# Five score banks at the start, two smaller routing groups at the end, and shared chunks moved behind the expert tiles

## The edit

The first 26 heads' scores rotate over five banks, the three score banks and the two banks of the transposed scores, which nothing else uses until the third step. The last four batches are routed as two groups of two: the first of the two groups is linked between the last pieces of attention and chunk 1, the last one where the group of four was. Nine shared chunks ahead of the tiles become seven, and the late sums are placed anew: three that came at the very end now come behind the last chunk but one. The order of the table's parts on VectorE is as before.

```diff
...
 TILE = 512
-PRE = 9
+PRE = 7
 EPS = 1e-5
...
     GQ = U * QB
-    GROUPS = B // U
+
+    FIRST_OF = list(range(0, B - U, U)) + [B - U, B - U // 2]
+    GROUPS = len(FIRST_OF)
+    IN_STEPS = GROUPS - 2
+
+    def batches(g):
+        return range(FIRST_OF[g], FIRST_OF[g + 1] if g + 1 < GROUPS else B)
+
+    def group_of(b):
+        return [b in batches(g) for g in range(GROUPS)].index(True)
+
+    def width(g):
+        return len(batches(g)) * QB
+
     LINKS = 30
...
-    LATE = [PRE - 2, PRE - 1] + [PRE + n for n in range(POST)]
+    LATE = list(range(WHOLE, CHUNKS))
...
-    LATE_BEHIND = {3: (0,), 4: (1, 2), 5: (3,), 6: (4, 5)}
-    AT_LAST = (6, 7, 8)
+    LATE_BEHIND = {3: (0,), 4: (1, 2), 5: (3,), 6: (4, 5), 7: (6, 7, 8)}
+    AT_LAST = ()
...
     S_BANK = [h % 3 for h in range(H - 1)] + [1]
-    S_AGO = [next(n for n in range(1, H) if S_BANK[h - n] == S_BANK[h]) for h in range(H)]
+
+    ALONE = 10
+
+    def score_bank(b, h):
+        return (H * b + h) % 5 if H * b + h < H + ALONE else S_BANK[h]
+
+    def maxima_before(b, h):
+        n = H * b + h
+        return next((m + 1 for m in range(n - 1, max(-1, n - H), -1) if score_bank(m // H, m % H) == score_bank(b, h)), 0)
...
         ps_shared = bank("ps_shared")
-        ps_s = [s_bank[n][:, :].rearrange("p (q t) -> p q t", q=QB) for n in range(3)]
+        ps_s = [a[:, :].rearrange("p (q t) -> p q t", q=QB) for a in s_bank + st_bank]
         ps_st = [st_bank[n][:, :].rearrange("p (q t) -> p q t", q=QB) for n in range(2)]
...
                     wait(pe, stacked[b % 2], STACKED * (b // 2 + 1))
-                wait(pe, max_done, H * b + h + 1 - S_AGO[h])
+                wait(pe, max_done, maxima_before(b, h))
...
                 part = slice(h % 2 * HALF, h % 2 * HALF + KR)
-                done = pe.matmul(ps_s[S_BANK[h]][:, q, :], q_stack[part, b % U, h // 2, q * P:(q + 1) * P],
+                done = pe.matmul(ps_s[score_bank(b, h)][:, q, :], q_stack[part, b % U, h // 2, q * P:(q + 1) * P],
                                  k_stack[part, b % U, h // 2, :], start=True, stop=True, skip_group_check=True)
...
                         pe.wait_ge(rows_filled[0], 1)
+                        pe.wait_ge(max_done, H + ALONE)
                     wait(pe, m_stacked[b % 2], 32 * (b // 2 + 1))
...
                     wait(pe, o_ready, OG * B)
+                if t > DRAIN:
+                    wait(pe, counts_kept, GROUPS - 1)
                 for q in range(QB):
...
                 wait(pe, route_links, LINKS * g + 17)
-                if g == GROUPS - 1:
-                    wait(pe, logits_kept, B)
-                pe.matmul(ps_before, earlier[:, :], chosen[:, :, :], start=True, stop=False, skip_group_check=True)
-                for n in range(1, GQ):
-                    pe.matmul(ps_before[:, n:GQ, :], ones_bf[:, :], chosen[:, 0:GQ - n, :], start=False,
-                              stop=n == GQ - 1, skip_group_check=True)
-                for n in range(GQ):
-                    last = pe.matmul(ps_all, ones_bf[:, :], chosen[:, n, :], start=n == 0, stop=n == GQ - 1,
+                if g >= IN_STEPS:
+                    wait(pe, logits_kept, B - GROUPS + 1 + g)
+                w = width(g)
+                pe.matmul(ps_before[:, 0:w, :], earlier[:, :], chosen[:, 0:w, :], start=True, stop=False,
+                          skip_group_check=True)
+                for n in range(1, w):
+                    pe.matmul(ps_before[:, n:w, :], ones_bf[:, :], chosen[:, 0:w - n, :], start=False,
+                              stop=n == w - 1, skip_group_check=True)
+                for n in range(w):
+                    last = pe.matmul(ps_all, ones_bf[:, :], chosen[:, n, :], start=n == 0, stop=n == w - 1,
                                      skip_group_check=True)
...
             route(t)
-            down(1)
+            for q in range(Q):
+                down_piece(1, q)
+                if q == 1:
+                    count(GROUPS - 2)
             xn2T_use(t + 1)
...
             o_copy(B - 1, OG - 1)
+            exp_logits(GROUPS - 2)
             square_piece(1, 0)
...
             high(2)
+            counts_copy(GROUPS - 2)
             xn2T_copy(t + 1)
...
                     (stats_out if n == "stats" else mean_variance_out)(B - 2)
+            def links(g, first, last):
+                for n in range(first, last):
+                    link(g, n)
+
+            links(g - 1, 0, 7)
             rectify_piece(1, 0)
...
             normalise(B - 1)
+            links(g - 1, 7, 10)
             rectify_piece(1, 2)
+            links(g - 1, 10, 12)
             rectify_piece(1, 3)
...
             mean_variance_out(B - 1)
+            links(g - 1, 12, 17)
             low(2)
+            links(g - 1, 17, LINKS)
             finish(1)
...
             table_of_tiles()
-            rectify(6)
-            low(7)
-            finish(5)
-            for b in range(7, ALL):
+            for b in range(6, ALL):
                 rectify(b)
```

More of the change, by code:

```diff
@@ L444, in build @@
         LATE_SLOT.update({n: n + 4 for n in range(2, 25)})
-        EVEN = GROUPS - 3
+        EVEN = IN_STEPS - 2
         def scatters_at(t):
@@ L456, in links_at @@
             found = []
-            for g in range(GROUPS - 1):
+            for g in range(IN_STEPS):
                 s = (t - (U * g + 2 * U)) * H + h
-                slots = LAST_SLOT if g == GROUPS - 2 else EVEN_SLOT if g < EVEN else LATE_SLOT
+                slots = LAST_SLOT if g == IN_STEPS - 1 else EVEN_SLOT if g < EVEN else LATE_SLOT
                 found += [(g, n) for n in sorted(slots) if slots[n] == s]
@@ L464, in exp_at @@
             g = t // U - 2
-            return g if t % U == 0 and 0 <= g < GROUPS - 1 and h == (1 if g == GROUPS - 2 else 4) else None
+            return g if t % U == 0 and 0 <= g < IN_STEPS and h == (1 if g == IN_STEPS - 1 else 4) else None
         def count_at(t, h):
@@ L470, in count_at @@
             if t == DRAIN - 2:
-                return GROUPS - 2
-            for g in range(GROUPS - 2):
+                return IN_STEPS - 1
+            for g in range(IN_STEPS - 1):
                 if t == U * g + 2 * U + (2 if g < EVEN else 1):
@@ L486, in group_scattered @@
         def group_scattered(eng, g):
-            for j in range(U):
-                batch_scattered(eng, U * g + j)
+            for b in batches(g) if g >= 0 else ():
+                batch_scattered(eng, b)
         def scattered_all(eng):
@@ L699, in scatter @@
                 wait(pool, xn2_ready, b + 1)
-                wait(pool, route_links, LINKS * (b // U + 1) - 1)
+                g = group_of(b)
+                wait(pool, route_links, LINKS * (g + 1) - 1)
                 for q in range(QB):
                     for r in range(TOP_K):
-                        at = b % U * QB + q
+                        at = (b - FIRST_OF[g]) * QB + q
                         pool.indirect_dma_start(out=slot_rows, out_offset=bass.IndirectOffsetOnAxis(
-                            choice_row[:, b // U % 2, r, at:at + 1], 0), in_=rows[:, b % RR, q, :],
+                            choice_row[:, g % 2, r, at:at + 1], 0), in_=rows[:, b % RR, q, :],
                             in_offset=None).then_inc(scattered[b % RR], 16)
@@ L1128, in logits_copy @@
                 wait(act, logits_done, b + 1)
-                if b % U == 0:
-                    wait(act, route_links, LINKS * (b // U - 1) + 2)
-                at = b % U * QB
+                g = group_of(b)
+                if b == FIRST_OF[g]:
+                    wait(act, route_links, LINKS * (g - 1) + 2)
+                at = (b - FIRST_OF[g]) * QB
                 act.activation(logits[:, at:at + QB, :], ps_logits, ACT.Copy).then_inc(logits_kept, 1)
@@ L1140, in exp_logits @@
                 wait(act, route_links, LINKS * g + 2)
-                act.activation(prob[:, :, :], prob[:, :, :], ACT.Exp).then_inc(logits_exp, 1)
+                act.activation(prob[:, 0:width(g), :], prob[:, 0:width(g), :], ACT.Exp).then_inc(logits_exp, 1)
             def concT_copy(t):
@@ L1331, in row_max @@
                 wait(dve, scores_done, H * b + h + 1)
-                dve.tensor_reduce(neg_max[:, b % 2, :, h], ps_s[S_BANK[h]][:, :, :], AX.X, ALU.max,
+                dve.tensor_reduce(neg_max[:, b % 2, :, h], ps_s[score_bank(b, h)][:, :, :], AX.X, ALU.max,
                                   negate=True).then_inc(max_done, 1)
@@ L1374, in link @@
                 wait(dve, route_links, LINKS * g + n)
-                marks_of = rows[:, g * U % RR:g * U % RR + U, :, D:ROW]
+                w = width(g)
+                marks_of = rows[:, FIRST_OF[g] % RR:FIRST_OF[g] % RR + w // QB, :, D:ROW]
                 if n == 0:
-                    wait(dve, logits_kept, U * (g + 1))
-                    last = dve.tensor_reduce(one_number[:, :, 0], logits[:, :, :], AX.X, ALU.max)
+                    wait(dve, logits_kept, batches(g)[-1] + 1)
```

(58 more changed lines are left out.)

## What the kernel has to compute

```python
x = x + attention(layernorm(x))            # 16 heads of depth 8, softmax over 256 keys, wo and bo
flat = layernorm(x).reshape(T, D)          # T = 8192, D = 128
probs = softmax(flat @ router_w.T)         # 8 experts
topk_p, topk_i = top_k(probs, 2)
topk_w = topk_p / maximum(topk_p.sum(-1), 1e-9)
combine[row, topk_i] += topk_w
for e in range(8):                         # mlp: square(relu(x @ w_fc.T)) @ w_proj.T, d_ff = 512
    out = out + mlp(flat, w_fc[e], w_proj[e]) * combine[:, e:e + 1]
x = x + out + mlp(flat, shared_fc, shared_proj)
```

## The kernel as it stood

| | before |
|---|---|
| median of 3 runs | 854.59 us (854.4 to 855.07) |
| profiled execution, its time | 854.48 us |
| profiled execution, span | 852.4 us |
| PE busy | 814.2 us (96%) |
| DVE busy | 724.2 us (85%) |
| ACT busy | 555.8 us (65%) |
| POOL busy | 477.4 us (56%) |

### One profiled run, no edit

How to read it: one execution, slowest core, us unless ns; L and a number is a source line. 1 busy time by engine, 2 the same in 40 slices (tenths; PEclk the granted TensorE clock), 3 DMA queues, 4 the chain that set the end, 5 groups by cost and what they waited for, 6 DMA issues and landing times.

```text
span 852.4 us, 22266 instructions
## 1 busy us (share of the span) xinstructions
PE 814.2 (96%) x7570; PEld 550.2 (65%) x7570; DVE 724.2 (85%) x1814; ACT 555.8 (65%) x1158; POOL 477.4 (56%) x591
## 2 busy tenths in 40 slices
PE   3879999999999999999999999999999999999997
PEld 2334545454544555555544567899989999999996
DVE  7878999999999999999999648877687777777788
ACT  2157988888888888888978654455455454555432
POOL 6113334436667666776757773415555655645677
PEclk9569999999999999999999999999999999999999
DMA  7655455646565555556462111435555555554198
GB/s 203 148 132 124 115 132 119 139 120 143 132 153 144 136 139 130 147 122 159 115 158 60 42 41 57 148 100 153 167 163 168 172 150 178 164 170 151 58 321 274
DMA packets 107806, 120.31 MB, mean 141 GB/s; under 512 B 12944, under 2 KB 82640, under 8 KB 107696
## 3 DMA queue, kind: packets, MB, share of 16 engines
q1 hardware_dynamic: 97984, 99.87, 44.2%
q0 software_dynamic: 8640, 18.24, 6.2%
q10 hardware_dynamic: 1072, 0.79, 0.3%
HBM read 68.94 MB, written 49.11 MB: 138 GB/s over the span
## 4 chain that ended last, share of the span: by engine, by line
PE 78%; DVE 12%; POOL 4%; issue 4%; ACT 1%; DMA 1%; DVEq 0%; SPq 0%; POOLq 0%
PE ps_o L882 14%; PE ps_s L848 14%; PE ps_s L1017 10%; PE ps_turn L1034 6%; PE ps_o L1034 6%; PE ps_st L1034 5%; DVE neg_max L1332 5%; PE ps_st L1017 3%; PE ps_st L871 3%; PE ps_shared L835 3%; PE ps_turn L822 2%; PE ps_turn L826 2%; PE ps_shared L994 2%; PE ps_turn L894 2%; PE ps_shared L917 1%
## 5 line engine op out<-in xcount | busy, mean ns | idle before, releaser
L1332 DVE TENSOR_REDUCE neg_max<-ps_s 128x2 f32<-128x512 f32 x512 | 336.3, 677 | 23.3 <-PE ps_s L848 19.6
L1112 ACT ACTIVATE prob_place<-ps_st 128x512 f32<-128x512 f32 x512 | 293.2, 601 | 53.6 <-PE ps_st L871 49.4
L784 POOL DMA_INDIRECT pair_rows<-y_place,mark_row x142 | 136.5, 961 | 128.4 <-DVE mark_row L1568 70.7
L848 PE MATMUL ps_s<-k_place,place 48*128 48x256 bf16 x1024 | 183.0, 283 | 18.6 <-DVE neg_max L1332 10.3
L871 PE MATMUL ps_st<-place,k_place 51*128 51x256 bf16 x1024 | 180.2, 276 | 0.2
L704 POOL DMA_INDIRECT slot_rows<-row_place,choice_row x128 | 126.3, 987 | 45.9 <-issue 35.1
L1184 ACT ACTIVATE k_place<-prob_place 128x512 f32<-128x512 f32 (+1 forms) x144 | 82.7, 602 | 98.7 <-DVE prob_place L1544 97.4
L848 PEld LDWEIGHTS ps_s<-k_place,place 48*128 48x128 bf16 x1024 | 66.3, 95 | 122.3 <-issue 55.8
L882 PE MATMUL ps_o<-prob_place,v_aug 128*32 128x256 f32 x2048 | 145.2, 391 | 0.0
L1544 DVE TENSOR_SCALAR prob_place<-ps_s 128x512 f32<-128x512 f32 (+1 forms) x162 | 104.2, 654 | 9.2 <-ACT k_place L1184 2.3
L1017 PE MATMUL ps_s<-xT_parts,fc_parts 128*128 128x512 f32 (+1 forms) x351 | 83.7, 382 | 0.0
(11 more groups left out here) (187 smaller groups left out, 1409.9 us busy)
## 6 DMA issues: line engine op xcount, KB each, us to landing
k_parts<-qk_place SPq DMA_DIRECT2D x93, 128.0 KB
place<-q_parts SPq DMA_DIRECT2D x62, 192.0 KB, 3.6
k_place<-k_parts SPq DMA_DIRECT2D x62, 192.0 KB, 4.2
place<-in_w_fc SPq DMA_DIRECT2D x39, 256.0 KB, 3.0
place<-in_w_proj SPq DMA_DIRECT2D x39, 256.0 KB, 3.0
place<-slot_rows SPq DMA_DIRECT2D x32, 272.0 KB, 2.9
q_parts<-qk_place SPq DMA_DIRECT2D x32, 192.0 KB
q_parts<-qk_place SPq DMA_DIRECT2D x32, 128.0 KB
```

Source lines behind the costliest of these rows:

```text
L784: pool.indirect_dma_start(out=pair_rows, out_offset=bass.IndirectOffsetOnAxis(mark_row[:, j % V, q:q + 1], 0), in_=y[:, j % V, q, :], in_o ...
L848: done = pe.matmul(ps_s[S_BANK[h]][:, q, :], q_stack[part, b % U, h // 2, q * P:(q + 1) * P], k_stack[part, b % U, h // 2, :], start=True, ...
L1112: act.activation(probs[:, other(h) % 8, :, :], ps_st[h % 2][:, :, :], ACT.Exp, scale=SCALE).then_inc(exp_done, 1)
L1332: dve.tensor_reduce(neg_max[:, b % 2, :, h], ps_s[S_BANK[h]][:, :, :], AX.X, ALU.max, negate=True).then_inc(max_done, 1)
```

## On the chip

The kernel needs nearly the same time, 0.5% more.

The kernel with the change takes 859.02 us (median of 6 runs, 856.91 to 860.31) against 854.66 us before (853.43 to 855.07): the ratio is 1.005, 95% interval 1.0038 to 1.0062. It became slower by half a per cent, 4.4 us. The profiled execution took 859.68 us with a span of 857.8 us, 5.4 us more than the 852.4 us of before. The executions of one kernel tend to fall into two groups some 2 us apart (here 856.91 us alone and five from 858.79 to 860.31), so rows of executions from different groups are compared by their lengths and not by their times.

What follows compares the result with a forecast made beforehand. TensorE was taken to bound the kernel nearly everywhere, but to wait for others where the change acts. Start -2, end -2.7, wait +5.6 and links +2 make +2.9 us: 857.5 us, range 851.5 to 862.

Steps and rivals of the forecast that it cites:

- The wait in the middle: Ahead of tile 0's turn: TensorE waits 5 to 6 us, taken as 5.6, for rows that hang on the table.
- A lower clock behind the wait: Middle of the kernel: a long wait of TensorE could lower its clock; named for the far side, no size given.
- The start: First steps: five banks take away two waits of VectorE for TensorE's projections, about 2 us less.
- The extra links: VectorE: 30 more links of about 0.2 us, some 6 us; 4 fall into idle time, 2 delay the table.
- The end: Kernel's end: two more chunks behind the tiles let the last sum follow TensorE directly, about 2.7 us less.

## Afterwards

### Why the prediction was right, and where a step of it missed

The prediction was slower by 0.3%, 857.5 us in a range from 851.5 to 862; measured were 859.02 us against 854.66. **The main cause is that seven shared chunks end before the first tile's rows can be there: TensorE stood idle 5.97 us ahead of the turn of tile 0, and because of this idleness ran the next 6 us at a lower clock, which cost another 2 us.** With eight chunks in front, the late sums at their old places and the rest of the change kept, there is no such wait and the kernel takes 851.45 us, some 3 us less than before the change; with nine in front it takes 854.61.

- *The wait in the middle: 5 to 6 us, taken as 5.6, since the table of tiles does not come sooner while TensorE gets to the turn two chunks sooner.* Right, 5.97 us in the trace, though both of its ends came later than forecast: TensorE was free for the turn at 540.77 us and not at 540.24, and the rows landed at 546.69 and not by 546.3. The row load was issued at 544.07, behind the table's last part at 541.53 and 1.55 us behind the first weight load, where the forecast had 0.4 us between the two loads at the least. With one group of four at the end instead of two of two, the scatters are the gate, the wait is 8.98 us and the time 861.4 us. With the table built 3.9 us earlier, counted from attention's last residual sum, the time fell to 857.18 us, and the wait moved to chunk 6, which VectorE then held up for 4.61 us.
- *A lower clock behind the wait: named as a danger, but left out of the sum.* This is the step that missed, a term of 2.0 us priced at nothing. The granted clock was 0.69 in the 10 us with the wait, the turn took 1.12 us instead of 0.60 and the down 5.20 instead of 3.73. With 24 unused products put into the wait the down took 3.74 us, and the lowest and highest runs fell by 2.1 and 1.9 us (the median from 859.02 to 856.02, of which some 1 us is only a larger share of executions whose attention ended sooner). So the idle time caused it, and not the loads that landed then: with eight chunks in front the DMA engines moved 249 GB/s from 548 to 550 us and the down took 3.74 us, after the change 245 GB/s and 5.20.
- *The start: five banks take away two of VectorE's waits, 2 us.* Mis-sized: VectorE came to the rounding of the second step's maxima 1.38 us sooner (47.28 for 48.66 us; at the least 1.0 us sooner in the other kernels with this start), and 0.83 us was left at the end of the steps. Six other executions with the same start began the last residual sum between 494.22 and 497.17 us, where this one began it at 496.94, so what is left there is known to no better than 1 us. The very wait that was read for this, 0.99 us ahead of a maximum near 28.7 us, is still there after the change, with the same length, at 28.55:

```profile
26.76 1.22 PE L848 MATMUL ps_turn<-qk_place,wk_sb 128*128 128x256 f32 x2
...
28.55 0.69 DVE L1365 TENSOR_REDUCE neg_max<-ps_st 128x2 f32<-128x512 f32 x1 [0.99 <-PE ps_s L870]
...
47.28 0.17 DVE L1374 CAST m_parts<-neg_max 128x32 bf16<-128x32 f32 x1
```

  The products of a projection, 1.22 us long, stand right ahead of those scores in TensorE's order, and TensorE had no lead there. More banks give room for a lead, but as the rows read, it was not room that it lacked at this place. VectorE's waits for the scores fell from 4.2 us to 3.4 between 20 and 50 us.
- *The extra links: 6 us of work on VectorE, of which 2 delay the table.* Right in kind, 1.22 us in the traces (the table came 0.39 us later though attention ended 0.83 us sooner). Most of the links fell into idle time as forecast, and links on half the columns took 0.18 to 0.19 us where they took 0.22. That start and links nearly cancel is what the kernel with nine chunks in front shows, ratio 0.9995 (0.9986 to 1.0005). With the extra links taken out and the five banks kept, the first weight load that waits for the table was issued 44.38 us behind attention's last residual sum, after the change 45.58: 1.2 us for the links.
- *The end: the last sums come directly behind TensorE, 2.7 us less.* Right, 3.0 us: from TensorE's last product to the end of the span went 5.6 us before and 2.6 after. The kernels with eight and nine chunks in front differ by this, 3.2 us.

In the profiled execution the terms make +5.4 us, the difference of the spans (857.8 - 852.4), where the prediction had +2.9. The clock adds 2.0, the start 1.2 and the wait 0.4; the links give back 0.8 and the end 0.3. So the forecast's time was 1.5 us off the median while its terms were off by up to 2 us, in part against each other: that it came so near is partly luck. The medians differ by 4.4 us; the remaining 1 us lies within the spread of the changed kernel's runs, 856.91 to 860.31 us.

### What to carry to other kernels

When filler work is moved from in front of a stage to behind it, lay the time at which the busy engine now arrives against the time at which the stage's last input is ready, for each input by itself: here shortening the scatters did nothing beyond the point at which the table became the last. Move only as much as the slack holds, here one chunk of 6.8 us and not two. And price a wait of several microseconds on TensorE at more than its length, by the rows of the work right behind it.

### What the runs showed of the hardware

- Behind a single wait of TensorE of 4.61 us the first part of an up took 4.21 us; behind a wait of 1.20 us it took 2.33.
- The granted clock in the records is not always to be trusted. In the profile before, it stands at 0.50 from 20 to 50 us; in that of the kernel with eight chunks in front it stands at 1.00, yet the same two products take the same 1.22 us. Before the change:

```profile
26.95 1.22 PE L826 MATMUL ps_turn<-qk_place,wk_sb 128*128 128x256 f32 x2
```

  and with eight chunks in front:

```profile
26.89 1.22 PE L848 MATMUL ps_turn<-qk_place,wk_sb 128*128 128x256 f32 x2
```

  Later such projections took 0.70 us in both profiles (from 57.16 and from 55.88 us), so the 1.22 us is the lower clock, and the 1.00 of that record is wrong. The Trainium skill's page "TensorE: Matmul & The Clock Gate" (section "Seeing it yourself") warns that such events have been seen to be unreliable on trn2; these rows agree. Here the durations of equal products tell the clock.
- With the same instructions up to the end of attention, some executions end it 2 to 3 us sooner, as TensorE's clock rises sooner in its first steps and stays up. In the profile after the change (an execution of 859.68 us) eight products at 64 us are slow:

```profile
64.02 1.08 PE L905 MATMUL ps_o<-prob_place,v_aug 128*32 128x256 f32 x8
```

  and in the profile of the kernel with 24 unused products (855.23 us) the same eight are not:

```profile
62.26 0.64 PE L905 MATMUL ps_o<-prob_place,v_aug 128*32 128x256 f32 x8
```

  The first began attention's last residual sum at 496.94 us, the second at 494.22. The twelve runs of the latter kernel lie in two groups, six from 854.85 to 855.34 us and six from 856.70 to 858.43.
- A product of 128 x 128 by 128 x 128 in float32 stands in the trace as two instructions, 24 of them as 48 in 5.52 us.
